# A hint for the closing branch at the head of the block loops of a two-layer state-space model

**Profiler page.** The page is one execution under the profiler, slowest core; times in us unless marked ns, Lnnn a source line. Parts: engine busy times, 40 slices in busy tenths (PEclk is TensorE's granted clock), DMA queues, the critical chain, the costliest instruction groups (busy, mean ns, idle before and its releaser), DMA issues. The chain is left out here.

```text
span 4614.2 us, 100057 instructions
## 1 busy us (share of the span) xinstructions
PE 4067.2 (88%) x38872; PEld 3615.4 (78%) x38872; DVE 3349.7 (73%) x5217; ACT 2923.4 (63%) x4904; POOL 2000.7 (43%) x1572
## 2 busy tenths in 40 slices
PE   4299999999999999948999999999999998599999
PEld 1288888888888888837888888888888887477777
DVE  8377777777878788745877777878787886466664
ACT  4366667666666666635767666666666665465664
POOL 7144444344434444422444344444444443466664
PEclk6699999999999999978999999999999999799999
DMA  8300100000000000020100000000000000322220
GB/s 314 120 17 32 37 30 29 29 29 29 29 29 29 29 29 29 24 86 18 39 27 31 29 29 29 29 29 29 29 29 29 29 29 22 122 87 87 84 89 37
DMA packets 108677, 221.05 MB, mean 48 GB/s; under 512 B 10760, under 2 KB 11272, under 8 KB 107272
## 3 DMA queue, kind: packets, MB, share of 16 engines
q1 hardware_dynamic: 108176, 214.25, 13.3%
HBM read 146.97 MB, written 67.24 MB: 46 GB/s over the span
## 5 line engine op out<-in xcount | busy, mean ns | idle before, releaser
L501 PE MATMUL l_ring<-l_u_hi,l_wi_lo 128*128 128x256 f32 x4608 | 1307.6, 284 | 14.9 <-DVE l_u_lo L922 8.6
L501 PE MATMUL l_ring<-l_u_lo,l_wi_hi 128*128 128x256 f32 x4608 | 1299.0, 282 | 0.0
L501 PE MATMUL l_ring<-l_u_hi,l_wi_hi 128*128 128x256 f32 x4608 | 1297.7, 282 | 0.0
L974 DVE SCALAR_TENSOR_TENSOR l_xc<-l_raw,l_prm,l_xc 128x256 f32<-128x256 f32 x1536 | 847.3, 596 | 106.1 <-ACT l_xc L751 88.0
L501 PEld LDWEIGHTS l_ring<-l_u_hi,l_wi_lo 128*128 128x128 f32 x4608 | 876.6, 190 | 26.7 <-DVE l_u_lo L922 9.4
L501 PEld LDWEIGHTS l_ring<-l_u_lo,l_wi_hi 128*128 128x128 f32 x4608 | 876.5, 190 | 9.0
L501 PEld LDWEIGHTS l_ring<-l_u_hi,l_wi_hi 128*128 128x128 f32 x4608 | 876.0, 190 | 0.0
L1120 POOL TENSOR_TENSOR l_rhs<-l_cum,l_small 32x1024 fp32r<-32x1024 f32 x256 | 496.3, 1939 | 513.9 <-PE l_wide L563 474.0
L1149 POOL TENSOR_TENSOR l_g<-l_g 128x512 f32<-128x512 f32 (+2 forms) x384 | 347.2, 904 | 794.6 <-ACT l_g L812 774.5
L1006 DVE TENSOR_TENSOR l_e<-l_e,l_ps_m 128x1024 f32<-128x1024 f32 x256 | 312.7, 1222 | 205.6 <-ACT l_e L800 201.6
L501 PE MATMUL l_ring<-l_wo_hi,l_g_lo 128*128 128x512 f32 x1024 | 411.5, 402 | 27.2 <-DVE l_g_lo L1026 26.2
(11 more groups left out here) (162 smaller groups left out, 8099.1 us busy)
## 6 DMA issues: line engine op xcount, KB each, us to landing
l_hn<-h_scratch SPq DMA_DIRECT2D x64, 512.0 KB, 4.0
l_res<-h_scratch SPq DMA_DIRECT2D x128, 256.0 KB, 3.8
h_scratch<-l_res SPq DMA_DIRECT2D x128, 256.0 KB, 2.1
m_rows<-in_x SPq DMA_DIRECT2D x16, 1024.0 KB, 9.4
h_scratch<-m_rows SPq DMA_DIRECT2D x16, 1024.0 KB, 7.1
f_x<-in_x SPq DMA_DIRECT2D x16, 1024.0 KB, 6.9
f_h<-h_scratch SPq DMA_DIRECT2D x16, 1024.0 KB, 8.8
out<-f_x SPq DMA_DIRECT2D x64, 256.0 KB, 2.0
```

The costliest lines, as they stand in the source:

```text
L501: last = nc.tensor.matmul(out, a, c, start=(k == 0), stop=(k == n - 1))
L974: ins = nc.vector.scalar_tensor_tensor(out=acc, in0=raw[:, (s + c) % 2, k, tap:tap + TB], scalar=prm_sb[:, w:w + 1], in1=acc, op0=ALU.mult ...
```

**Old kernel.**

- median of 3 runs: 4615.42 us (4614.64 to 4618.33)
- profiled execution: 4616.07 us
- its span: 4614.2 us
- PE busy: 4067.2 us, 88%
- DVE busy: 3349.7 us, 73%
- ACT busy: 2923.4 us, 63%
- POOL busy: 2000.7 us, 43%
- granted clock of PE, mean: 0.951

**Reference program.**

```python
# per layer: h = layernorm(h); h = mamba2(h) + res
zxbcdt = u @ in_w.T                      # 512 -> 2*1024 + 2*64 + 16
z, xBC, dt = split(zxbcdt)
dt = softplus(dt + dt_bias)
xBC = silu(causal_conv4(xBC) + conv_b)   # 4 taps, per channel
x, B, C = split(xBC)                     # 16 heads of 64, 64 states
# scan over the tokens of a sequence, per head:
#   state = exp(dt*A) * state + (dt * x_t) B_t ;  y_t = state C_t
y = (y + D * x) * silu(z)
y = y * rsqrt(mean(y*y) + eps) * rms_w
out = y @ out_w.T
```

**Modification.** The loop is opened through the program object instead of the engine, for the same single engine, with the option `hint_back_edge`. Registers, counts, waits and the order of all other instructions stay. `channel_mix` and its loop at L1249 are as before.

```diff
-            with eng.Fori(b0 + first, b0 + nseq - 1) as b:
+            with nc.Fori(b0 + first, b0 + nseq - 1, engines=[eng.engine], hint_back_edge=True) as b:
                 for s in range(NB):
                     body(b, s, True, True)
```

**After the run.** Run time went down by 1.1%.

The changed kernel took 4564.9 us (median of 5 runs, 4562.2 to 4576.7) against 4615.4; the ratio is 0.9891 with a 95% interval of 0.9878 to 0.9905, 50.5 us. The forecast was 4564 us.

What follows compares the result with a forecast made beforehand. PE's stops of some 3 us at 11 taken closing branches were taken as the loss; 64.7 - 4.7 - 8.5 = 51.5 us off the 4615.4 median gave 4564 us, own range 4549 to 4583 (0.70), with rival A 4549 to 4592 (0.80).

Steps and rivals of the forecast that it cites:

- The price of an edge: At the 11 taken closing branches of both layers' loops: 64.7 us lost together, 5.9 per edge, nothing caught up.
- What stays per edge: At a hinted taken branch: branch 0.16, register instructions 0.2, hint 0.07 us; 0.43 per edge, 4.7 us stay.
- The clock: On PE behind hinted edges: the remaining idle gap lowers the clock at 5 of 11, 1.7 us each, 8.5 us.
- Exit: At the two untaken hinted branches: up to 5.9 us each, 12 together, if the next block is displaced; taken as 0.
- Rival A: Only some engines are served, DVE's stop stays: 0.9 to 2.5 us per edge, 4574 to 4591 us; chance 0.10.
- Rival B: Hint at the pass head fetches the target too early, gone by the branch: 0.9 us more, 4616 us; chance 0.13.
- Rival C: Hint's fetch displaces the next block at the pass head, PE stops there: +77 us, 4692; 0.06 with other losses.

Runs made afterwards that it cites:

- the second profile: Changed kernel run again, unchanged, profiled without any stopped PE edge: 4565.9 us, ratio 0.9892 to the kernel before.
- slot 0: Changed kernel with PE's loop head on the first slot of a block of code in both layers: 4567.2 us, ratio 0.9890.
- filler: Changed kernel with six more 192-column matmuls on PE at the end of each sequence's last block, ahead of L604: 4571.6 us, ratio 0.9903.
- both: Changed kernel with the six extra PE matmuls and PE's loop head on the first slot of a block of code: 4561.0 us, ratio 0.9883.
- slot 239: Changed kernel with PE's loop head on slot 239 of 256 of its block of code in both layers: 4597.1 us, ratio 0.9962.

**Why the prediction was right, step by step.**

**The price of an edge, 64.7 us for 11**: right. Written out, ten of the eleven blocks that held an edge take 55.0 to 55.1 us like their neighbours, the other 56.6, and the hinted kernel without a miss keeps 12.7 us of it.

**What stays per edge.** The forecast had 0.43 us for the branch, the hint and the registers, 4.7 us. The branch was under-sized: in the two profiles of the changed kernel it took 357 to 372 ns at ten of twelve edges of layer 1, 461 and 467 at the other two, and 440 to 503 at the hits of layer 0, not the 239 of the earlier trace rows. The hint was over-sized: 36 ns in the median on PE, at most 45, not 70. PE's idle time before L539 is 0.54 to 0.70 us. That makes 0.5 to 0.6 us per edge, some 6 us.

**The clock, 5 of 11 edges at 1.7 us**: right in kind, a little high. Four of the nine edges that hit in the first profile and three of eleven in the second had a mean of 0.88. The 1.7 us were an estimate, 0.12 x 14, and no run shows that term as such. What the traces show is a stretch with a granted clock of 0.50 (from 912 to 915 us behind the taken branch at 905.1 in the kernel before, 1.00 from 915 to 918) and the price of one: in the two profiles the three hits of layer 1 with a mean of 0.88 take 57.2 us from block end to block end, the nine with 1.00 55.6 to 55.8, 1.4 to 1.6 us less. That makes four to six and a half us instead of 8.5.

**A term that was missing**: the second stop in layer 0, up to 0.75 us, some 1.5 us in the second profile. Adding the three, 12 to 14 us stay, against 13.2 in the sum. That the total came within 1 us of the median owes something to terms that were off in opposite directions, the branch and the second stop low, the hint and the clock high. The ends of its own range were summed loosely: with all of the 64.7 us gained the time is 4551, not 4549, and with 4.7 + 19 + 12 us left it is 4586, not 4583; the forecast doesn't rest on them.

**Misses.** The forecast let the hint work at every edge. In the seven profiles with PE's hint at the head of the pass (the changed kernel twice, PE alone, slot 0, filler, both, slot 239), 4 of 77 taken edges missed: 4 of 35 in layer 0, none of 42 in layer 1. The two misses of the first profile make 11.2 of the 12 us by which it is longer than the second; whether misses also spread the executions without a trace is not shown. What each miss shows is that no packet of q8 came in the last 13 us ahead of the branch, while ahead of every hit one came, at 4.2 to 11.8 us. Why that happens in layer 0 is open. It isn't the hint on PE: without one it is so at one of layer 0's five edges in the kernel before and at three of five with the hint on all but PE, and at none of layer 1. It isn't the hint on the other engines, since the kernel with PE's hint alone missed too. The place of the code in its block isn't ruled out, since the run with slot 0 had a single miss.

**Exit**: right at 0. The two branches that fall through took 88 ns, 83 before, and PE goes on behind them without a stop: L539 begins 0.35 us after L604 at both.

**Rival A** had the right mechanism and a wrong price, 10 to 27 us where the run shows none: the step that failed is "0.9 to 2.5 us per edge stay", which counted the wait that appears and not the one behind it that shrinks. **Rival B** is out by the hint at the end of the pass, 5.3 us ahead of the branch without effect at six of six edges of layer 1, and by the 50.5 us of the changed kernel. **Rival C**: no stop of 3.5 us came behind the head. In the two profiles of the changed kernel the longest idle stretch without a releaser there, behind L539, is 0.75 us, in layer 0. But a stop in its place does exist, 1.4 to 2.25 us at every edge with slot 239, where the next block's packet starts 1.1 to 1.5 us behind the branch.

**What to carry to other kernels.**

Look at the recorded duration of the closing branch of every hardware loop (3.3 to 3.9 us for the taken ones on PE here), and at the time from a branch to the engine's next record: on ACT and DVE the branch took 40 to 72 ns, and the next record came 2.8 and 2.9 us after it. Where PE stops like this, try a hint at the head of the body: here it took 50.5 us off, of the 64.7 that the edges cost, and as much on PE alone (4567.95 us against 4564.9). Try the place of the loop head as well: slot 239 of its block cost some 30 us against slot 0 (4597.1 and 4567.2). Where the program may grow, measure the loop written out too: here that took another 27 us, of which some 9 are the 0.5 to 0.9 us that each of 13 passes cost inside.

**What was not expected of the hardware.**

- A hint that executes 5.3 us before its branch, longer than the 3.5 us stop, did nothing at six of six edges of layer 1, where the last packet of q8 came 10.8 to 11.0 us before the branch, ahead of the hint. It helped at two edges of layer 0, where one came 4.2 to 4.4 us before the branch, behind the hint.
- A hinted branch that hits costs 357 to 508 ns on PE, the taken one of the last stage's loop, which has no hint, 225 to 241, one that falls through 76 to 92.
- 4 of 77 edges with PE's hint at the head missed, all in layer 0, each without a packet of q8 in the last 13 us. Such gaps stand in layer 0 of the kernels without PE's hint too; their cause the runs don't show.
- A stop of PE's sequencer cost more than its length here: 40.3 us of idle time at 11 edges, 3.7 each, came to 5.9 us per edge, with a mean clock of 0.76 or 0.88 over the 14 us that followed.
